# One projection for keys and queries, the mean logit on VectorE, and the last row tile finished from PSUM

## Chip, cores and metric

One core of one Trainium2 chip. The metric is the device time of one launch in microseconds. The kernel is a program with its own instruction list for each engine: TensorE (PE), VectorE (DVE), ScalarE (ACT), GpSimd (POOL) and SyncE (SP), which here only issues DMAs. The engines meet through semaphores alone.

## What is computed

Inputs are x (4096 x 256) and a dense 4096 x 4096 adjacency matrix that is mostly zero, with weights W1 (256 x 64), W2 (64 x 64), W3 (256 x 64), U1, U2, U3 (two of 256 x 256 each), gamma and beta. All is fp32.

```python
h = maximum(layernorm(x), 0)
S = adj + eye;  Rf = S / S.sum(axis=1, keepdims);  Rb = S / S.sum(axis=0)[:, None]
Xf = Xb = Xa = h;  Z = 0
for s in range(2):
    logits = Xa @ W1 @ W2 @ (Xa @ W3).T                 # 4096 x 4096
    A = softmax over the smallest set of each row's largest logits whose softmax sum reaches 0.9
    Xf = Rf @ Xf;  Xb = Rb @ Xb;  Xa = A @ Xa
    Z = Z + Xf @ U1[s] + Xb @ U2[s] + Xa @ U3[s]
Y = h + Z
return x + layernorm(Y) * gamma + beta
```

## The kernel before

**Tiling.** The 4096 rows are 32 row tiles (T) of 128, spread over the partitions. Logits of a tile are 128 x 4096 and lie in one of three buffers (BUFS) of `probs`. A column group is 512 columns, so there are eight (NGROUP), each of four row tiles (GROUP). x is loaded and normalised in four parts (PARTS) of eight tiles.

**Stages.** They run one after the other, with overlaps at the seams.
1. Start (to 64.50 us). SP loads x in four DMAs of 1 MB. For each part VectorE makes the statistics (`part_stats`, L961) and the scale and shift (`part_affine`), with a square root on ScalarE between them; ScalarE then normalises all eight tiles of the part (`normalise`, L561). TensorE transposes four tiles into a group (L749), ScalarE copies the transposed columns (`transposed`, L544), and `project` makes the keys (L760) and the queries (L765) with two separate pairs of fp32 products into separate banks. Keys and queries are each split in a high part rounded by ScalarE (L550, L552) and a low part that VectorE subtracts (`k_low` L989, `q_low` L1005), so that the logits come from two fast products. The key weights are loaded twice side by side, so keys stand on both partition halves, high in one and low in the other; queries are doubled likewise. Queries go to DRAM and come back a tile at a time (`load_q`, one 128 KB DMA per tile).
2. Logits of tiles 0 to 2 (`logit_rows`, L791 and L792), adjacency products of tiles 0 to 2 (`adj_piece`, L805), the first choice of entries (to 133 us).
3. Step 1, 32 tiles (133 to 1230 us). For a tile TensorE transposes the masked weights (L817), multiplies the transposed blocks with the nodes (`weighted`, L828), makes an adjacency product ahead (L805) and the logits of the tile three ahead. ScalarE runs passes over a tile's 4096 exponentials, which bracket the cut (`search_pass`, L599 to L634), and copies transposed blocks (L643). VectorE moves logits from PSUM (`evacuate`, L1030), narrows the cut (`find_cut`), takes the eight largest of each of 16 segments below the bracket's upper end (L1202, L1207) and masks (`mask`). GpSimd adds up columns of the adjacency matrix.
4. Projections of step 2 (1230 to 1267 us), like those of the start but from `big`, with the key weights loaded again.
5. Values (to 1495 us): each tile's three results are multiplied with U (L886), scaled and moved by VectorE for the first rows (`value_rows`, L1066 to L1071) and by ScalarE for the rest.
6. Step 2, 32 tiles (1495 to 3012 us), with more adjacency work per tile. A tile's result goes through ScalarE (`new_rows`, L651), GpSimd (`add_attended`, L479), VectorE (`row_stats`, L1055), GpSimd (`spread`, L485 to L491), ScalarE (`inverse_std`, L656 and L658) and GpSimd (`write_rows`, L497 to L505), and SP stores it (L325).
7. Tail: tiles 30 and 31 pass through that chain.

**The mean logit.** ScalarE's first guess of a tile's cut (L603) needs each row's mean logit. Before, VectorE sums the keys over the columns (L993, then `sum_keys`, L998 and L999), TensorE multiplies each tile's queries with that sum (`key_mean`, L772 and L773, two products of two columns) right behind the tile's last weighted products and ScalarE reads them out (`read_means`, L584). This happens for three tiles up front and for 29 in each step's tiles.

**The order of the work** is written out by hand: each engine runs its list in program order. On VectorE a tile is `choose(t + 1)`, with the first half of the evacuation of tile t + 3 between the maxima and the rest, then `row_stats` (step 2), then the second half of that evacuation, then the adjacency sums. Before the first tile of step 1 its order is: evacuations of tiles 0 to 2, `read_adj(0)`, `read_adj(1)`, `choose(0, 0)`, `read_adj(2)`. A `read_adj` waits for the adjacency product of its tile and frees TensorE's bank for the next.

**The full search.** If a row's threshold is not among the eight largest of its segment, a flag sends VectorE into `resolve` (L1302 on), which repeats passes over the whole tile.

The order of GpSimd's list at the end is: `add_attended(31)`, `write_rows(30)`, `spread(31)`, `write_rows(31)`. SP stores tile 30, waits for it, loads the rows of x for tile 31 and stores tile 31.

## Time and profile before

| | us |
|---|---|
| runs | 3036.2, 3038.48, 3035.68 |
| median | 3036.2 |
| the profiled execution, time | 3034.77 |
| the profiled execution, span | 3032.8 |
| TensorE busy | 2954.4 (97%) |
| VectorE busy | 2555.9 (84%) |
| ScalarE busy | 2227.7 (73%) |
| GpSimd busy | 1037.7 (34%) |

The span is the time from the first to the last recorded work of the profiled execution; its own time is 2 us longer. The mean granted clock of TensorE over it is 0.991. Busy shares are averages over stages with different limits: the seams between stages are where TensorE waits.

### The profile page before, as it was taken

Reading aid. Unit: us, or ns where it says so; the run is one execution under the profiler, and the core shown is the slowest. Engines: PE = TensorE matmul, PEld = TensorE weight load, DVE = VectorE, ACT = ScalarE, POOL = GpSimd, SP = SyncE. Lnnn points to the kernel's source line nnn. Section 1 sums busy time; section 2 is a strip of 40 time slices with the busy share of each in tenths; the row PEclk is TensorE's granted clock in tenths of the full one; section 3 lists DMA queues with packets and bytes.
Section 4 is the critical chain, followed back from the end, with each engine's and each line's share of the span. In section 5 each row is a group of like instructions: output and inputs, shape, how many; then the busy total and the mean of one; then the engine's idle time right before and its main releaser. Section 6 shows DMA issues by size and latency. Waiting matters only on the chain.

```text
span 3032.8 us, 40771 instructions
## 1 busy us (share of the span) xinstructions
PE 2954.4 (97%) x12164; PEld 2093.7 (69%) x12164; DVE 2555.9 (84%) x7930; ACT 2227.7 (73%) x3108; POOL 1037.7 (34%) x1535
## 2 busy tenths in 40 slices
PE   6899999999999998999999999999999999999997
PEld 4688888888888886544466666666666666666665
DVE  5688888888888887346299999999999999999995
ACT  5788778888778886394478787877778787877771
POOL 0645545445554440035213222222223222222323
PEclk9999999999999998999999999999999999999999
DMA  5322222222222220200211121111111121111110
GB/s 164 95 66 64 64 64 67 64 67 63 67 64 66 63 64 12 69 19 23 62 47 56 50 60 53 56 53 57 54 55 57 50 60 53 56 53 56 53 51 28
DMA packets 126024, 177.81 MB, mean 59 GB/s; under 512 B 13232, under 2 KB 60144, under 8 KB 125680
## 3 DMA queue, kind: packets, MB, share of 16 engines
q1 hardware_dynamic: 124896, 173.98, 19.2%
q14 instruction: 248, 2.03, 0.2%
q8 instruction: 96, 1.57, 0.2%
q10 hardware_dynamic: 784, 0.23, 0.0%
HBM read 157.38 MB, written 16.78 MB: 57 GB/s over the span
## 4 chain that ended last, share of the span: by engine, by line
PE 94%; ACT 2%; DVE 2%; issue 1%; POOL 1%; DMA 0%; ACTq 0%; DVEq 0%; POOLq 0%
PE sx L805 43%; PE acc L828 29%; PE tr L817 7%; PE logits L791 4%; PE logits L792 4%; PE sx L886 2%; PE acc L886 2%; PE logits L760 1%; PE logits L765 1%; ACT dump L620 1%; ACT nodes L561 1%; PE tr L867 0%; PE tr L749 0%; DVE shared L1207 0%; DVE scratch L1202 0%
## 5 line engine op out<-in xcount | busy, mean ns | idle before, releaser
L620 ACT ACTIVATE dump<-probs,minus 128x4096 int8<-128x4096 f32 x320 | 1185.1, 3703 | 1.4 <-ACT minus L634 0.7
L828 PE MATMUL acc<-nodes,xt 128*128 128x256 f32 x4096 | 976.2, 381 | 9.2 <-ACT xt L643 8.8
L828 PEld LDWEIGHTS acc<-nodes,xt 128*128 128x128 f32 x4096 | 773.3, 191 | 209.9 <-issue 103.1
L805 PE MATMUL sx<-big,adj_ring 128*128 128x512 f32 x2048 | 915.2, 592 | 1.1 <-issue 0.8
L643 ACT ACTIVATE xt<-tr 128x512 f32<-128x512 f32 x512 | 300.4, 593 | 535.3 <-PE tr L817 499.8
L805 PEld LDWEIGHTS sx<-big,adj_ring 128*128 128x128 f32 x2048 | 372.1, 190 | 387.6 <-issue 387.1
L805 PE MATMUL sx<-nodes,adj_ring 128*128 128x257 f32 x2048 | 481.5, 380 | 1.2 <-DVE rinv L1041 1.2
L426 POOL TENSOR_TENSOR parts<-adj_ring 128x256 f32<-128x256 f32 x256 | 264.1, 1032 | 546.4 <-DMA adj_ring<-adj_t_dram 501.5
L805 PEld LDWEIGHTS sx<-nodes,adj_ring 128*128 128x128 f32 x2048 | 373.4, 190 | 47.9 <-DVE rinv L1041 2.0
L1030 DVE TENSOR_SCALAR_CACHE_REDUCE probs<-logits 128x1024 f32<-128x1024 f32 x256 | 305.2, 1221 | 107.2 <-PE tr L817 85.5
L817 PE MATMUL tr<-ident,probs 128*128 128x128 f32 x2048 | 311.3, 275 | 18.2 <-DVE small L1353 18.2
L1207 DVE MAX8 shared<-scratch 128x8 f32<-128x256 f32 x960 | 319.0, 405 | 0.0
L817 PEld LDWEIGHTS tr<-ident,probs 128*128 128x128 f32 x2048 | 251.2, 141 | 70.8 <-issue 15.1
L1202 DVE SCALAR_TENSOR_TENSOR scratch<-probs,small 128x4096 f32<-128x4096 f32 x64 | 289.8, 4528 | 2.3
L599 ACT ACTIVATE probs<-probs,small 128x4096 f32<-128x4096 f32 x64 | 237.1, 3704 | 1.6 <-DVE small L1034 1.6
L791 PE MATMUL logits<-k_stack,q_tile 128*128 128x512 f32 x512 | 226.5, 442 | 1.5 <-issue 1.5
L1242 DVE MATCH_REPLACE8 scratch<-shared,scratch 128x264 f32<-128x264 f32 x512 | 206.5, 419 | 0.0
L792 PE MATMUL logits<-k_stack,q_tile 128*128 128x512 f32 x512 | 201.4, 393 | 0.0
L485 POOL TENSOR_TENSOR small<-bn 128x1 f32<-128x1 f32 x32 | 6.1, 191 | 506.4 <-DVE bn L1055 506.4
L430 POOL TENSOR_TENSOR parts<-parts 128x128 f32<-128x128 f32 x248 | 170.3, 687 | 19.4
L1332 DVE SCALAR_TENSOR_TENSOR probs<-probs,small 128x4096 f32<-128x4096 f32 x32 | 147.8, 4618 | 0.0
L1161 DVE SCALAR_TENSOR_TENSOR scratch<-probs,bracket 128x4096 f32<-128x4096 f32 x32 | 143.8, 4494 | 1.1
(243 smaller groups left out, 3291.6 us busy)
## 6 DMA issues: line engine op xcount, KB each, us to landing
adj_ring<-adj_t_dram SPq DMA_DIRECT2D x512, 256.0 KB, 2.8
q_dram<-probs SPq DMA_DIRECT2D x32, 256.0 KB, 2.5
q_tile<-q_dram SPq DMA_DIRECT2D x64, 128.0 KB, 2.8
nodes<-x_in_dram SPq DMA_DIRECT2D x4, 1024.0 KB, 10.3
base_dram<-parts SPq DMA_DIRECT2D x32, 128.0 KB, 1.7
parts<-base_dram SPq DMA_DIRECT2D x32, 128.0 KB, 2.2
x_in<-x_in_dram SPq DMA_DIRECT2D x32, 128.0 KB, 2.0
out_dram<-x_in SPq DMA_DIRECT2D x32, 128.0 KB, 3.0
```

The source lines that it names most:

```text
L426: seq(pool.tensor_tensor(out=cols_part[:, :, :], in0=piece[:, :, 0:64], in1=piece[:, :, 64:128], op=ALU.add))
L599: act.activation(probs[:, b, :], probs[:, b, :], ACT.Exp, bias=negmax[:, b:b + 1], scale=-1.0, accum_out=z).then_inc(passes_done, 1)
L620: act.activation(dump[:, :], probs[:, b, :], func, bias=minus[:, e:e + 1], accum_out=into[:, b, e:e + 1]).then_inc(passes_done, 1)
L643: act.activation(xt[:, k % 2, :], tr[:, k % 2, :], ACT.Copy).then_inc(xt_ready, 1)
L791: nc.tensor.matmul(o, q_tile[:, b, 0, :], k_stack[:, cs], start=True, stop=False)
L792: ins = nc.tensor.matmul(o, q_tile[:, b, 1, :], k_stack[:, cs], start=False, stop=True)
L805: ins = nc.tensor.matmul(sx[:, 0:width], adj_ring[:, k % RING, c, :], src[:, ch, 0:width], start=ch == 0, stop=ch == T - 1)
L817: ins = nc.tensor.transpose(tr[:, k % 2, j * P:(j + 1) * P], probs[:, b, (k * TB + j) * P:(k * TB + j + 1) * P], ident[:, :])
L828: ins = nc.tensor.matmul(acc[:, 0:D], xt[:, k % 2, j * P:(j + 1) * P], nodes[:, ch, 0:D], start=ch == 0, stop=ch == T - 1)
L1030: v.tensor_scalar(probs[:, b, k * LW:(k + 1) * LW].rearrange("p (j n) -> p j n", j=2), logits[:, pair, :], -1.0, None, ALU.mult, ALU.min, ...
L1202: q(v.scalar_tensor_tensor(out=window[:, :, 0:SEG], in0=whole, scalar=cut, in1=whole, op0=ALU.is_lt, op1=ALU.mult, accum_out=below))
L1207: v.max(cand[:, 8 * k:8 * k + 8], window[:, k, 0:SEG])
```

## The change

1. x comes in eight DMAs of 512 KB; statistics wait for each four tiles. Statistics of parts 0 and 1 go first. Of each part's eight tiles ScalarE normalises four and VectorE the other four (`part_rows`: a multiply-add and a maximum each). The table for the square root is loaded early, and the roots are issued apart from the normalising.
2. Key and query weights are joined in one operand `w_kq`, so one pair of products per group gives keys on partitions 0 to 63 and queries on 64 to 127. The logits banks rotate over four. ScalarE rounds each on its half and sums the keys as it does so; VectorE makes both low parts and needs no reduction of its own. The queries in DRAM take half the space, and each tile's load is two DMAs of 64 KB to the two partition halves. The doubled weights, and their second load, go; gamma is loaded during step 2's value stage, since its place holds `wq_t` until then.
3. The mean logit: once per step TensorE multiplies the key sum with the transposed query weights (`mean_weights`), which gives a row of 256 weights on all partitions; VectorE copies it (`read_mean_row`) and, per tile, multiplies it with the tile's rows and sums (`mean_of`). In step 1 that stands ahead of the second evacuation of a tile, in step 2 all 32 are made in the value stage. `key_mean` and `read_means` go.
4. `choose(0, 0)` of step 1 comes right behind `read_adj(0)`; `read_adj(1)` is done inside it, behind the maxima.
5. VectorE finishes the last tile from PSUM (`finish_last`), with two small steps on ScalarE; its x is loaded ahead into a free adjacency buffer, and its result leaves from another. GpSimd's last step is `write_rows(30)`; SP stores tile 30, waits for it, and stores tile 31.

The diff, cut to its core:

```diff
@@ sync
-            for k in range(PARTS):
+            for k in range(2 * PARTS):
+                ts = slice(k * GROUP, (k + 1) * GROUP)
                 sp.dma_start(nodes[:, ts, 0:D], x.rearrange("(t p) d -> p t d", p=P)[:, ts, :]).then_inc(x_loaded[k], 16)
...
-                    sp.dma_start(q_tile[:, b, :, :].bitcast(F32), q_dram[s, at(u), :, :, :]).then_inc(q_loaded[b], 16)
+                    for half in range(2):
+                        sp.dma_start(q_tile[half * DA:(half + 1) * DA, b, :, :].bitcast(F32),
+                                     q_dram[s, at(u), :, :, :].rearrange("a p h n -> (a p) h n")).then_inc(q_loaded[b], 16)
...
+                    if s and t == T - 1:
+                        sp.wait_ge(adj_used, 2 * T * NPIECE)
+                        sp.dma_start(x_last, x[(T - 1) * P:T * P, :]).then_inc(x_last_loaded, 16)
                     tile(t, t % BUFS)
             store_rows((T - 2) * P, T - 1, (T - 1) * 16)
-            load_x((T - 1) * P)
-            store_rows((T - 1) * P, T, T * 16)
+            sp.wait_ge(last_ready, 1)
+            sp.dma_start(out[(T - 1) * P:T * P, :], out_last).then_inc(o_stored, 16)
+            sp.wait_ge(o_stored, T * 16)
@@ gpsimd
-            add_attended(T - 1, (T - 1) % BUFS)
             write_rows(T - 2, (T - 2) % BUFS)
-            spread(T - 1)
-            write_rows(T - 1, (T - 1) % BUFS)
@@ scalar
-                act.wait_ge(k_full, G + 1)
-                act.activation(k_stack[:, cs], logits[:, g % 2, :], ACT.Copy).then_inc(k_hi, 1)
-                act.wait_ge(q_full, G + 1)
-                act.activation(q_parts[:, 0, cs].bitcast(F32R), logits[:, 2 + g % 2, :], ACT.Copy).then_inc(q_hi, 1)
+                act.wait_ge(kq_full, G + 1)
+                act.activation(k_stack[0:DA, cs], logits[0:DA, g % 4, :], ACT.Copy,
+                               accum_out=key_sums[:, g:g + 1]).then_inc(k_hi, 1)
+                act.activation(q_parts[DA:P, 0, cs].bitcast(F32R), logits[DA:P, g % 4, :], ACT.Copy).then_inc(q_hi, 1)
...
-                for t in range(k * PER_PART, (k + 1) * PER_PART):
+                for t in range(k * PER_PART, k * PER_PART + GROUP):
                     act.activation(nodes[:, t, 0:D], nodes[:, t, 0:D], ACT.Relu, bias=ln_b[:, t:t + 1],
...
+                    act.wait_ge(mean_ready, means_before(t, s) + 1)
+                    q(act.activation(gain, means[:, at(t)], ACT.Identity, scale=1.0 / N, bias=negmax[:, b:b + 1]))
...
-                        if k == 0 and 0 < t < T - 2:
-                            read_means(s * (T - 2) + t + 1, (b + 2) % BUFS, 1)
...
-            new_rows(1, T - 1, (T - 1) % BUFS)
             inverse_std(T - 2)
-            inverse_std(T - 1)
+            act.wait_ge(last_var, 1)
+            act.activation(last[:, 1:2], last[:, 0:1], ACT.Ln).then_inc(last_log, 1)
+            act.wait_ge(last_log, 1)
+            act.activation(last[:, 2:3], last[:, 1:2], ACT.Exp, scale=-0.5).then_inc(last_root, 1)
@@ tensor
                 for c in range(DC):
-                    ins = nc.tensor.matmul(logits[:, g % 2, :], w3d[:, c, :], group_t[G % 2][:, c, :], start=c == 0, stop=c == DC - 1)
-                ins.then_inc(k_full, 1)
-                if g >= 2:
-                    pe.wait_ge(q_done, G - 1)
-                for c in range(DC):
-                    ins = nc.tensor.matmul(logits[:, 2 + g % 2, :], wq[:, c, :], group_t[G % 2][:, c, :], start=c == 0, stop=c == DC - 1)
-                ins.then_inc(q_full, 1)
+                    ins = nc.tensor.matmul(logits[:, g % 4, :], w_kq[:, c, :], group_t[G % 2][:, c, :], start=c == 0, stop=c == DC - 1)
+                ins.then_inc(kq_full, 1)
+            def mean_weights(s):
+                pe.wait_ge(key_summed, s + 1)
+                nc.tensor.matmul(acc[:, 0:D], key_sum[:, :], wq_t, start=True, stop=True).then_inc(mean_full, 1)
...
-                        if k + 1 == NTB and remain > 3:
-                            pe.wait_ge(q_loaded[b], (nth + 1) * 16 + loads(b, s) * 16)
-                            key_mean(s, b, 0).then_inc(mean_full, 1)
@@ vector
+            def part_rows(k):
+                later = range(k * PER_PART + GROUP, (k + 1) * PER_PART)
+                dve.wait_ge(affine_ready, k + 1)
+                for t in later:
+                    seq.mark(v.tensor_scalar(nodes[:, t, 0:D], nodes[:, t, 0:D], ln_a[:, t:t + 1], ln_b[:, t:t + 1], ALU.mult, ALU.add))
+                seq.wait()
+                for t in later:
+                    v.tensor_scalar(nodes[:, t, 0:D], nodes[:, t, 0:D], 0.0, None, ALU.max).then_inc(h_half, 1)
...
+            def mean_of(s, t):
+                rows = big[:, t, D:2 * D] if s else nodes[:, t, 0:D]
...
+                v.scalar_tensor_tensor(out=window[:, t % NSEG, 0:D], in0=rows, scalar=1.0, in1=mean_row[:, :], op0=ALU.mult,
+                                       op1=ALU.mult, accum_out=means[:, t:t + 1]).then_inc(mean_ready, 1)
+            part_stats(0)
+            part_stats(1)
             for k in range(PARTS):
-                part_stats(k)
                 part_affine(k)
-                if k >= 2:
+                part_rows(k)
+                if k + 2 < PARTS:
+                    part_stats(k + 2)
+                else:
                     group_low(0, k - 2)
...
+                def finish_last():
...
+                    dve.wait_ge(x_last_loaded, 16)
+                    seq.mark(v.tensor_tensor(x_last, x_last, bet[:, :], ALU.add))
+                    dve.wait_ge(sx_read, 2 * T)
+                    dve.wait_ge(xt_used, 2 * T * NTB)
+                    seq(v.scalar_tensor_tensor(out=y_t[b], in0=acc[:, 0:D], scalar=rkept[:, b:b + 1], in1=y_t[b],
+                                               op0=ALU.mult, op1=ALU.add))
+                    seq(v.bn_stats(bn_last, y_t[b]))
...
+                    v.tensor_tensor(var, squares, half, ALU.add).then_inc(last_var, 1)
+                    seq.mark(v.scalar_tensor_tensor(out=y_t[b], in0=y_t[b], scalar=mean, in1=gam[:, :], op0=ALU.subtract, op1=ALU.mult))
...
+                    dve.wait_ge(last_root, 1)
...
+                    v.scalar_tensor_tensor(out=out_last, in0=y_t[b], scalar=half, in1=x_last, op0=ALU.mult,
+                                           op1=ALU.add).then_inc(last_ready, 1)
...
                     if left > 3:
+                        if s == 0:
+                            mean_of(0, t + 3)
                         evacuate(t + 3, b, 1, t)
...
                     read_adj(0)
-                    read_adj(1)
+                    choose(0, 0, lambda: read_adj(1))
+                    read_adj(2)
                 else:
                     for r in range(V_DVE):
                         value_rows(r)
+                        for u in (2 * r + 2, 2 * r + 3):
+                            if u < T:
+                                mean_of(1, u)
...
-                    row_stats(T - 1, (T - 1) % BUFS)
+                    finish_last()
```

## Rows read from the trace of the kernel before

**Rows 1.** The page: shares of the chain that ended last, by engine.
```profile
PE 94%; ACT 2%; DVE 2%; issue 1%; POOL 1%; DMA 0%; ACTq 0%; DVEq 0%; POOLq 0%
```

**Rows 2.** Windows, steps 1, 2: us; busy (count) PE, PEld, DVE, ACT, POOL; clock; DMA; GB/s.
```profile
145.00:1126.00 981.00, 981.00 (x4968) 853.80 (x4966) 849.66 (x2427) 780.49 (x1055) 490.60 (x669) 1.00 0.22 65
1495.00:2955.00 1460.00, 1459.71 (x5330) 917.30 (x5328) 1390.20 (x4608) 1144.00 (x1559) 366.58 (x574) 1.00 0.18 54
```

**Rows 3.** VectorE's waits, 135 to 1155 us: total us, times, longest.
```profile
DVE probs L1030 <- PE tr L817: 85.5, 29, 3.4
```

**Rows 4.** VectorE's waits, 1495 to 2955 us, same columns.
```profile
DVE probs L1030 <- PE logits L792: 12.1, 25, 0.6
```

**Rows 5.** Timeline of the start: start, duration, engine, line, operation, tiles, idle before.
```profile
7.04 2.71 DVE L961 BATCH_NORM_STATS2 parts<-nodes 128x6 f32<-128x256 f32 x8 [5.96 <-DMA nodes<-x_in_dram]
...
13.89 0.20 DVE L977 RECIPROCAL cinv<-rinv 128x8 f32<-128x8 f32 x1 [3.23 <-ACT rinv L558]
...
15.35 4.04 ACT L561 ACTIVATE nodes<-nodes,rinv,ln_a 128x256 f32<-128x256 f32 x8 [1.49 <-DVE rinv L983]
...
64.50 0.47 PE L791 MATMUL logits<-k_stack,q_tile 128*128 128x512 f32 x1 [1.46 <-issue]
```

**Rows 6.** Timeline around the first choice, same columns.
```profile
96.28 0.19 ACT L620 ACTIVATION_READ_ACCUMULATOR dump<-probs,minus 128x1 f32 x1
...
105.71 14.18 PE L805 MATMUL sx<-nodes,adj_ring 128*128 128x257 f32 x64 [0.58 <-DVE rinv L1041]
...
121.36 0.56 DVE L1210 TENSOR_TENSOR small<-small 128x1 f32<-128x1 f32 x1
...
133.47 1.94 PE L817 MATMUL tr<-ident,probs 128*128 128x128 f32 x8 [13.57 <-DVE small L1353]
```

**Rows 7.** Timeline of TensorE and ScalarE in the projections of step 2.
```profile
1236.61 1.04 PE L749 MATMUL tr<-ident,big 128*128 128x128 f32 x8
...
1237.31 1.09 ACT L544 ACTIVATE xt<-tr 128x512 f32<-128x512 f32 x2
...
1237.48 1.88 PE L760 MATMUL logits<-dump,shared 128*128 128x512 f32 x4
...
1240.92 1.04 PE L749 MATMUL tr<-ident,big 128*128 128x128 f32 x8
```

**Rows 8.** Timeline of the tail.
```profile
3011.86 3.63 PE L828 MATMUL acc<-nodes,xt 128*128 128x256 f32 x16
...
3012.06 0.60 ACT L643 ACTIVATE xt<-tr 128x512 f32<-128x512 f32 x1 [1.57 <-PE tr L817]
...
3017.56 0.20 POOL L409 TENSOR_TENSOR pads<-ident 128x1 f32<-128x1 f32 x1
...
3023.67 0.33 SPq L329 DMA_DIRECT2D x_in<-x_in_dram  x1
...
3030.68 0.34 SPq L325 DMA_DIRECT2D out_dram<-x_in  x1
```

**Rows 9.** Timeline of VectorE in the value stage: one scaling from PSUM.
```profile
1294.14 0.48 DVE L1066 TENSOR_SCALAR big<-acc,rinv 128x256 f32<-128x256 f32 x1 [0.57 <-PE acc L886]
```

**Rows 10.** Groups by line and shape: busy us, mean ns of one, idle before.
```profile
L1202 DVE SCALAR_TENSOR_TENSOR scratch<-probs,small 128x4096 f32<-128x4096 f32 x64 | 289.8, 4528 | 2.3
```

**Rows 11.** Timeline of TensorE between two tiles of step 2.
```profile
2075.91 1.89 PE L828 MATMUL acc<-nodes,xt 128*128 128x256 f32 x8
...
2078.08 1.90 PE L828 MATMUL acc<-nodes,xt 128*128 128x256 f32 x8
2079.63 0.35 PE L772 MATMUL acc<-key_sum,q_tile 128*128 128x2 f32 x1
...
2080.44 1.02 PE L805 MATMUL sx<-big,adj_ring 128*128 128x512 f32 x2
```

**Rows 12.** Busy time by stretch, two windows of loading; columns as in rows 2.
```profile
7.00:12.00 5.00, 1.19 (x4) 0.93 (x4) 3.53 (x15) 0.04 (x1) 0.00 (x0) 1.00 1.11 363
15.00:20.00 5.00, 1.97 (x8) 1.57 (x8) 3.71 (x17) 4.65 (x10) 0.00 (x0) 1.00 1.07 390
```

More of the change, by code:

```diff
@@ L160, in build @@
         small = sb("small", [P, 46])
+        x_last = adj_ring[:, 0, 0:2, :].rearrange("p a n -> p (a n)")
+        out_last = adj_ring[:, 1, 0:2, :].rearrange("p a n -> p (a n)")
+        bn_last, last = shared[:, 0:6], shared[:, 8:16]
         part_min = sb("part_min", [P, BUFS, LCH])
@@ L184, in build @@
         sums = sb("sums", [P, BUFS, 2])
-        means = sb("means", [P, 2 * BUFS])
-        key_sums = sb("key_sums", [P, NGROUP + 1])
-        key_sum = sb("key_sum", [P, 2], F32R)
+        means = sb("means", [P, T])
+        key_sums = sb("key_sums", [DA, NGROUP + 1])
+        key_sum = sb("key_sum", [DA, P])
+        wq_t = gam[0:DA, :]
+        mean_row = x_in
         points = sb("points", [P, BUFS, 3])
@@ L361, in _ @@
                     sp.wait_ge(masked, T)
-                    for half in range(2):
-                        sp.dma_start(w3d[:, :, half * DA:(half + 1) * DA],
-                                     W3.rearrange("(c p) n -> p c n", p=P)).then_inc(w_loaded, 16)
                     sp.wait_ge(cols_added, T * NPIECE)
@@ L740, in transpose_group @@
                 G = s * NGROUP + g
[L741 to L742 removed]
+                if s == 0 and g // 2 < PARTS:
+                    pe.wait_ge((h_ready, h_half)[g % 2], (g // 2 + 1) * GROUP)
                 if G:
@@ L1383, in _ @@
                         group_low(1, g)
-                    sum_keys()
+                    sum_keys(1)
                     seq(v.memset(window[:, :, SEG:], 0.0))
+                    read_mean_row(1)
+                    for u in (0, 1):
+                        mean_of(1, u)
                 if s == 0:
@@ L1390, in _ @@
                             dve.wait_ge(q_stored, 32 * (NGROUP - 1))
-                        for half in range(2):
-                            evacuate(u, u, half)
+                        evacuate(u, u, 0)
+                        if u == 0:
+                            read_mean_row(0)
+                        mean_of(0, u)
+                        evacuate(u, u, 1)
                     read_adj(0)
-                    read_adj(1)
+                    choose(0, 0, lambda: read_adj(1))
+                    read_adj(2)
                 else:
```

164 lines of the change are left out of this document (90 added, 74 removed).

## The prediction
> **What bounds the kernel now.** I read the page's chain first, then the busy time by stage, then who waits inside each stage, then the single steps at the seams. The chain that ended last lies 94% on TensorE [rows 1]. By stage that is sharper: over 981 us of step 1 TensorE is busy 981.00, over 1460 us of step 2 it is busy 1459.71, at a granted clock of 1.00 [rows 2]. So inside the steps only TensorE's own work counts, as long as VectorE keeps pace. In step 1 VectorE waits 85.5 us in 29 tiles for TensorE, 2.95 per tile [rows 3]: room. In step 2 the wait for logits is 12.1 us in 25 tiles, about 0.4 per tile over the stage [rows 4]. There VectorE is all but a second bound. Outside the steps TensorE waits: the first logit product starts only at 64.50 [rows 5], the first transposes of weights wait 13.57 for VectorE and start at 133.47 [rows 6], the projections between the steps repeat every 4.31 [rows 7], and the last product ends at 3015.49 while the last store is issued at 3030.68 [rows 8]. The change touches all of these.
>
> **Start, part one: to the first logits.** Before, ScalarE normalises eight row tiles per part in 4.04, after VectorE's 2.71 of statistics and small steps; from the end of the statistics (9.75) to ScalarE's start (15.35) are 5.60, of which 3.23 is VectorE waiting for the root, so about 2.4 of small steps per part, which I split 0.9 before and 1.4 behind the root [rows 5]. After, half a part is VectorE's: four multiply-adds and four maxima of 128x256. No row has this form. The ends: 0.48 as the PSUM-reading scaling of the same width [rows 9], and 0.28, the share of 256 columns in a pass of 4.53 over 4096 [rows 10]; I take 0.34, the statistics' rate (2.71/8), the nearest form on these very rows, so 2.75 per part. VectorE's order then gives: x of half a megabyte lands at about 5 instead of 7.04; two parts of statistics to 12.2; affine(0) 13.9; then rows, statistics, affine in turn: 13.9 + 2.75 + 3.6 + 1.4 = 21.7 for affine(1), 29.4 for affine(2), and with rows(2) and one group's low parts (1.4) 34.9 for affine(3). ScalarE's four rows (2.0) and a short queue end at 38.0. Five groups remain: TensorE's 2.6 each (below) gives 50.3 for the last but its tail; high and low parts 2.7 more: the first logit product at 53.0 instead of 64.50, 11.5 earlier. VectorE's first three parts of rows stand on that path, so the ends of the price move it by −1.4 and +3.4: 51.5 to 56.4.
> The Trainium skill ("VectorE: DVE Perf Modes", the perf-mode tier table) lists scalings from SBUF to SBUF in fp32 at two elements per cycle; by that these eight would be an estimated 0.2 each and the product would start near 50. No row has such an instruction, so the sum stays with 0.34.
>
> **Start, part two: to the first transposes.** Before, VectorE takes in the sums of adjacency tile 1 ahead of its search, so the search starts only at 105.7, though ScalarE's last pass over tile 0 ended at 96.47; it is through its sixteen maxima at 121.36 and done just before 133.47 [rows 6]. After, the search starts when the passes end and tile 1's sums are taken in behind the maxima. Counted from the first logit product: passes end at 31.97 before, some 2.4 later after (the mean row's copy and first mean stand ahead of half of tile 0's evacuation), 34.4; maxima to 50.1 (15.7, as before); taking in the sums 0.55; TensorE's third adjacency tile 14.18 (it can't start sooner, its bank is what was just read); so transposes at 65.6, against 68.97. VectorE's own end, 62.7, is earlier: TensorE is late next. Together 53.0 + 65.6 = 118.6 against 133.47: **gain 14.9**, from 10 (high price, and 1.4 of added waits) to 17.
>
> **Key means inside the steps.** Removed per tile: two narrow products on TensorE and a ScalarE read. With them, from a tile's last eight weighted products to the next block takes 2.36 (2078.08 to 2080.44); the same stretch without them 2.17 (2075.91 to 2078.08) [rows 11]. The product's own 0.35 lies partly beside others, so 0.19 counts, for 29 tiles in each step: **5.5 per step**. Bounds: zero (next transposes or VectorE late instead) and 0.25 × 29 = 7.3. Added in step 1: one product-and-sum over 128x256 on VectorE per tile. The same operation over 4096 columns takes 4.53, in proportion 0.28 [rows 10]; the scaling of equal width 0.48 [rows 9]; I take 0.5, the upper end. It fits six times into 2.95 [rows 3] and costs nothing; without that cover it would be 14.5. It stands ahead of the second evacuation of a tile, so the next logits' bank frees 0.5 later, within the same slack. ScalarE's first guess waits for this mean, which is ready well before its pass. In step 2 nothing is put into VectorE's tiles. Splitting the query load in two 64 KB halves adds an issue on the sync queue per tile; nothing else in step 1 or 2 waits there in the rows, so nil.
>
> **Projections between the steps.** A group takes 4.31, of which two pairs of products take 3.44 (1237.48 to 1240.92), so 1.72 a pair [rows 7]. With one pair 2.59. ScalarE's work per group, two copies (1.09 for both) and two of the same width, is 2.2, and VectorE's falls by one reduction: TensorE still bounds. Six periods of 1.65 to 1.72, and 2.15 at the last group whose chain loses a pair and a reduction: **12.1**, bounds 10 to 13.5.
>
> **Value stage.** Two means per value row are put on VectorE, 0.9 to 1.0, against waits like the 0.57 ahead of a scaling [rows 9]; early rows with an evacuation have a little less than that free, later ones more. I charge **−0.7**, bounds 0 and −3 (two tenths for each of 15 rows).
>
> **Tail.** Before, TensorE ends at 3015.49, GpSimd works through two tiles in turn, the last store goes at 3030.68 and the profile ends at 3032.8, 2.1 later [rows 8]. After, VectorE finishes from PSUM: scaling-and-add and statistics, 0.9; small dependent steps with two of ScalarE's, 1.6; product and sum 0.9: about 3018.9. But the sync queue first stores tile 30. Its GpSimd steps to the stored block took 3017.56 to 3023.67, 6.1; they now start when ScalarE, done with its last copy at 3012.66, has made the root, 3013.1: stored at 3019.2. The last store goes at about 3019.3, the end is 3021.4: **gain 11.3**, 9 to 12.5. The x of the last tile is loaded long before; were it late, 2 us.
>
> **Sum.** 14.9 + 5.5 + 12.1 − 0.7 + 5.5 + 11.3 = 48.6. The profiled execution took 3034.77 (span 3032.8): 2986.2. The median of the runs is 1.4 above the profiled one, so 2987.6.
>
> **Rivals.**
> VectorE bounds the start: rows at 0.48 or waits between its dependent steps put the first logit product at 57 or 58; 4 to 6 less gain: 2992 to 2994. For it: VectorE's chain is the longest there. Against: the half rows of ScalarE run beside it. 0.10.
> VectorE bounds step 2: with 0.4 of waits per tile [rows 4], any shift of an evacuation makes the 0.19 vanish: 2993. Against: nothing is added in those tiles. 0.07.
> Smaller loads of x: if the eight half-megabyte pieces came in more slowly than four of one, a quarter more time (my choice) on the 11.5 us that 4 MB take at the rate seen, the start would move by some 3: 2990.6. Against it the windows: 363 GB/s while the large pieces were coming, 390 while pieces of 256 KB and below were [rows 12]. 0.03. The Trainium skill ("DMA: Bandwidth & Descriptors", section Bandwidth) states that loads should be batched to 1 MiB or more for three quarters of the peak; by that rule this edit loses, and the trace does not bear it out.
> Slower: a tile falls into the full search. The mean logit, now rounded otherwise, sets ScalarE's first guess; if for one row the threshold is not among the eight largest of its segment, VectorE runs some twelve more passes over all 4096 columns. At 4.53 each [rows 10] that is 54 for one tile, nearly all on the path, since VectorE has 3 free in a tile: 3042. One such tile decides the sign. Now none occurs: no line of that search has an instruction in the trace, while the pass ahead of the maxima runs 64 times, once per tile and step [rows 10]. 0.04.
> No change: the edits do what they say but their stages are re-bound by what I haven't named: 3036. 0.02.
>
> **How the numbers follow.** The forecast 0.74, rivals 0.10, 0.07, 0.03, 0.04, 0.02. The bounds, with the start (−5, +2), step 2 and step 1 (−5.5, +2 each), projections (−2, +1.4), value stage (−2.3) and tail (−2.3, +1.2) not all falling the same way, reach about 8 below and 13 above; that takes in the three smaller rivals. Range 2979 to 3001. About 0.2% (6 us) is what a measurement of this kernel can tell from no change; faster by more 0.94, same 0.02, slower 0.04.
>
> **What would show it.** First logit product near 53, first transposes near 118.6 with TensorE's third adjacency tile right ahead; groups 2.6 apart in the projections; 2.17 where 2.36 stood; VectorE still waiting over 2 per tile in step 1 and about 0.4 to 0.2 in step 2; last store near 3019.3 less the gains before it. It is wrong if VectorE is busy without a wait to the first logits, if tiles of step 1 get no shorter, or if any instruction of the full search appears.

## The result

The changed kernel takes 2988.32 us (median of four runs, 2986.72 to 2989.35) where the kernel before takes 3036.02: a ratio of 0.9841, 95% interval 0.9824 to 0.9858. The forecast was 2987.6. Its profiled execution has a span of 2987.2 against 3032.8, so 45.6 us are to be found by stage; the forecast's sum was 48.6. Most terms came out within one microsecond, and two seams cost more than was put down for them.

The page of the changed kernel shows the same picture as before: the chain that ended last lies on TensorE, and GpSimd's 1% of it is rounded to 0%. First the chain's shares, then busy time by stretch in both steps (us, then busy us and instructions of TensorE, its weight loads, VectorE, ScalarE and GpSimd, granted clock, DMA share, GB/s), then what VectorE waited for in step 1 and in step 2 (us in total, times, longest).

```profile
PE 94%; ACT 2%; DVE 2%; issue 1%; DMA 0%; POOL 0%; SPq 0%; DVEq 0%; ACTq 0%; POOLq 0%
```
```profile
132.00:1113.00 981.00, 981.00 (x4939) 851.21 (x4938) 866.32 (x2509) 783.61 (x1038) 500.22 (x683) 1.00 0.20 65
1500.00:2900.00 1400.00, 1400.00 (x5080) 877.01 (x5079) 1342.32 (x4409) 1095.47 (x1467) 374.74 (x564) 1.00 0.17 55
```
```profile
DVE probs L1056 <- PE tr L826: 67.4, 28, 2.8
...
DVE probs L1056 <- PE logits L801: 1.5, 4, 0.4
```

Both steps are still TensorE's [rows 2]. VectorE's waits in step 1 are 2.4 per tile where they were 2.95 [rows 3]: most of the difference is the mean that it took over. In step 2 they fell from 12.1 to 1.5 [rows 4], although it got nothing to do there: TensorE became faster, and VectorE's room went with that (with the narrow products put back, in e1 below, the same wait is 10.1 again).

The stages are cut where TensorE turns to something new, at six places; the seventh cut is the end of the span. Three of the places in the kernel before are in [rows 5, 6, 8]; the other three are these: the first transposes of the projections, the first value product and the first transposes of step 2.

```profile
1230.36 1.06 PE L749 MATMUL tr<-ident,big 128*128 128x128 f32 x8 [0.72 <-issue]
...
1269.84 1.98 PE L886 MATMUL sx<-u_all,xt 128*128 128x512 f32 x4 [0.25 <-ACT xt L665]
...
1494.29 1.04 PE L817 MATMUL tr<-ident,probs 128*128 128x128 f32 x8
```

The timeline of TensorE in the changed kernel at the same six places (start, duration, line, tiles, idle before; at the first value product also the next one):

```profile
52.49 0.47 PE L800 MATMUL logits<-k_stack,q_tile 128*128 128x512 f32 x1 [2.95 <-DVE k_stack L1009]
...
120.65 1.03 PE L826 MATMUL tr<-ident,probs 128*128 128x128 f32 x8
...
1211.08 1.06 PE L770 MATMUL tr<-ident,big 128*128 128x128 f32 x8 [0.61 <-issue]
...
1238.85 3.29 PE L892 MATMUL sx<-u_all,xt 128*128 128x512 f32 x4
1241.97 1.88 PE L892 MATMUL acc<-u_all,xt 128*128 128x512 f32 x4
...
1465.39 1.04 PE L826 MATMUL tr<-ident,probs 128*128 128x128 f32 x8
...
2977.17 3.63 PE L837 MATMUL acc<-nodes,xt 128*128 128x256 f32 x16
```

| stage | before | after | gain | forecast |
|---|---|---|---|---|
| start to first logit product | 64.50 | 52.49 | 12.01 | 11.5 |
| to the first transposes | 68.97 | 68.16 | 0.81 | 3.4 |
| step 1 | 1096.89 | 1090.43 | 6.46 | 5.5 |
| projections to the first value product | 39.48 | 27.77 | 11.71 | 12.1 |
| values and first adjacency tile | 224.45 | 226.54 | −2.09 | −0.7 |
| step 2 to the last sixteen products | 1517.57 | 1511.78 | 5.79 | 5.5 |
| from there to the end of the span | 20.94 | 10.03 | 10.91 | 11.3 |
| sum | 3032.80 | 2987.20 | 45.60 | 48.6 |

### The profile page after: what moved, and what is told of

The parts are those of the page before. It is cut to its first block, busy times and chain, and to the rows that moved or that the text cites. A ratio compares the mean times of both kernels' runs of the same rounds, so it can differ in the third digit from the quotient of the medians.

```text
span 2987.2 us, 40593 instructions
## 1 busy us (share of the span) xinstructions
PE 2921.8 (98%) x11978; PEld 2067.4 (69%) x11978; DVE 2591.3 (87%) x8090; ACT 2217.6 (74%) x3047; POOL 1046.9 (35%) x1519
## 4 chain that ended last, share of the span: by engine, by line
PE 94%; ACT 2%; DVE 2%; issue 1%; DMA 0%; POOL 0%; SPq 0%; DVEq 0%; ACTq 0%; POOLq 0%
PE sx L814 44%; PE acc L837 29%; PE tr L826 7%; PE logits L801 4%; PE logits L800 4%; PE sx L892 2%; PE acc L892 2%; ACT dump L640 1%; PE logits L782 1%; PE tr L770 0%; PE tr L873 0%; ACT probs L618 0%; DVE shared L1262 0%; DVE scratch L1257 0%; DVE parts L970 0%
## 5 line engine op out<-in xcount | busy, mean ns | idle before, releaser
L1056 DVE TENSOR_SCALAR_CACHE_REDUCE probs<-logits 128x1024 f32<-128x1024 f32 x256 | 304.7, 1219 | 76.7 <-PE tr L826 67.4
L1257 DVE SCALAR_TENSOR_TENSOR scratch<-probs,small 128x4096 f32<-128x4096 f32 x64 | 288.0, 4500 | 2.3
L450 POOL TENSOR_TENSOR parts<-parts 128x128 f32<-128x128 f32 x248 | 178.8, 721 | 19.4
```

The source lines that it names most:

```text
L1056: v.tensor_scalar(probs[:, b, k * LW:(k + 1) * LW].rearrange("p (j n) -> p j n", j=2), logits[:, pair, :], -1.0, None, ALU.mult, ALU.min, ...
L1257: q(v.scalar_tensor_tensor(out=window[:, :, 0:SEG], in0=whole, scalar=cut, in1=whole, op0=ALU.is_lt, op1=ALU.mult, accum_out=below))
```

## The experiments

All are the changed kernel with one thing altered (e9 the same thing at three places, e12 three things). The table gives each one's median, its ratio to the kernel before (runs on the same chip, 95% interval), and the stages of its profiled execution, cut as above: L to the first logit product, C to the first transposes, S1, P to the first value product, V, S2, E to the end.

| kernel | us | ratio | L | C | S1 | P | V | S2 | E |
|---|---|---|---|---|---|---|---|---|---|
| changed | 2988.32 | 0.9841 (0.9824 to 0.9858) | 52.49 | 68.16 | 1090.43 | 27.77 | 226.54 | 1511.78 | 10.03 |
| e1_products_back | 2998.49 | 0.9873 (0.9856 to 0.9889) | 52.44 | 67.58 | 1095.61 | 28.28 | 225.24 | 1517.57 | 10.08 |
| e2_vector_step2 | 3015.18 | 0.9929 (0.9913 to 0.9946) | 52.97 | 67.56 | 1089.07 | 28.54 | 224.98 | 1539.18 | 10.10 |
| e3_vector_step1 | 2996.66 | 0.9878 (0.9852 to 0.9903) | 52.59 | 67.63 | 1089.34 | 28.69 | 226.55 | 1511.77 | 10.13 |
| e4_pair_twice | 3010.25 | 0.9925 (0.9899 to 0.9951) | 60.52 | 69.61 | 1089.26 | 41.39 | 225.50 | 1511.77 | 10.05 |
| e5_old_tail | 2998.70 | 0.9891 (0.9865 to 0.9917) | 52.28 | 69.47 | 1089.08 | 28.33 | 225.21 | 1511.77 | 20.76 |
| e6_sums_first | 2996.02 | 0.9865 (0.9849 to 0.9882) | 52.41 | 71.17 | 1092.62 | 27.77 | 226.80 | 1528.03 | 10.10 |
| e7_four_loads | 2990.43 | 0.9858 (0.9842 to 0.9875) | 53.91 | 69.52 | 1089.43 | 28.53 | 224.99 | 1511.77 | 10.05 |
| e8_rows_on_scalar | 2992.00 | 0.9861 (0.9838 to 0.9883) | 54.73 | 69.33 | 1089.33 | 28.70 | 226.51 | 1511.77 | 10.13 |
| e9_no_idle | 2995.35 | 0.9864 (0.9849 to 0.9879) | 53.90 | 71.48 | 1090.47 | 31.16 | 224.55 | 1511.77 | 10.07 |
| e10_mean_later | 2986.28 | 0.9834 (0.9819 to 0.9849) | 52.57 | 64.94 | 1090.66 | 27.78 | 226.72 | 1511.77 | 10.06 |
| e11_sums_before_maxima | 2984.32 | 0.9827 (0.9812 to 0.9842) | 52.23 | 64.03 | 1090.47 | 28.16 | 225.42 | 1519.87 | 10.02 |
| e12_all_three | 2990.05 | 0.9842 (0.9828 to 0.9855) | 53.86 | 60.35 | 1090.85 | 31.17 | 224.54 | 1517.37 | 10.06 |

Where a stage is unaltered, L lies between 52.2 and 53.0, C between 67.6 and 69.6, S1 between 1089.1 and 1090.5, P between 27.8 and 28.7 and V between 225.0 and 226.8; S2 repeats to a hundredth where TensorE sets it. So a stage by itself tells more than the whole, but a difference under 2 in C or V tells little without its rows.

### Is the step TensorE's, and what is a key mean worth

```diff
@@ weighted, tensor
+                if more:
...
+                    nc.tensor.matmul(acc[:, D:D + 2], q_tile[:, b, 0, :], k_stack[:, 0:2], start=True, stop=False)
+                    ins = nc.tensor.matmul(acc[:, D:D + 2], q_tile[:, b, 1, :], k_stack[:, 0:2], start=False, stop=True)
                 ins.then_inc(xt_used, 1)
```

> The changed kernel with two narrow TensorE products (two columns each) put back behind the last weighted products of 29 tiles per step; nobody reads them. Theory (TensorE sets the length of both steps): 0.19 to 0.22 per tile, so the stretch from the first transposes to the projections grows from 1090.4 by 5.5 to 6.5 and step 2 from 1511.8 (first transposes to the last sixteen products) by 5.5 to 6; total about 2999.5. Rival (VectorE, left with 1.5 us of waits, sets step 2): step 2 grows by less than 2, total about 2994.

Step 2 is 1517.57 again, to the hundredth that of the kernel before, so the two narrow products alone are its gain of 5.79: 0.20 for each of 29 tiles. Step 1 grows by 5.18, 0.18 per tile, and by up to 6.5 against the shortest unaltered one. VectorE's wait for logits in step 2 is back as well:

```profile
DVE probs L1061 <- PE logits L801: 10.1, 22, 0.8
```

The rival is out: VectorE did not set step 2 in these executions. But it is close, as the next run shows.

```diff
@@ tile, vector (e2: s == 1, once; e3: s == 0, four times)
                     if left > 3:
+                        if s == 1:
+                            seq(v.scalar_tensor_tensor(out=window[:, 0, 0:D], in0=nodes[:, 0, 0:D], scalar=1.0, in1=nodes[:, 1, 0:D],
+                                                       op0=ALU.mult, op1=ALU.mult, accum_out=shared[:, 0:1]))
```

> The changed kernel with one more VectorE product-and-sum over 128x256 in each of 29 tiles of step 2, where the means of step 1 stand; its result is not used. Theory (VectorE is all but a second bound there, 1.5 us of waits in all): each costs its 0.5 to 0.6, so 13 to 16 in step 2, total about 3002. Rival (the waits that show are not the room that there is, TensorE alone sets the step): under 3.

> The changed kernel with four more VectorE products-and-sums over 128x256 in each of 29 tiles of step 1, ahead of the tile's mean; their results are not used. Theory (VectorE waits 67 us in 28 tiles, 2.4 each, so this much is covered): four times 0.5 to 0.6 is 2.0 to 2.4 per tile, step 1 grows by 0 to 5. Rival (work ahead of the second evacuation is on the path, since TensorE's next logits wait for the bank that it frees): 58 to 70 more.

In step 2 one such instruction, 0.41 and 0.08 for its sum, makes the step 27.4 longer, 0.94 per tile: twice its own price and above what was expected. TensorE now waits there for VectorE's sums, 25 times. Here short waits do mean that there is no room. In step 1 four of them, 0.55 to 0.67 each, left the profiled execution as it was (1089.34), with VectorE's waits for the transposes down from 67.4 in 28 tiles to 1.5 in 2: the room of 2.4 per tile is real, and four fill it to the brim. Two other executions of this kernel took 3003 and 3007. No profile shows where: e4, e5, e7 and e8, which add nothing to step 1, have one execution each that is 8 to 18 longer than their median, so it is open whether step 1 ran over.

### What the start and the projections owe to which edit

```diff
@@ project, tensor (e4)
-                for c in range(DC):
+                for c in (0, 1, 0, 1):
                     ins = nc.tensor.matmul(logits[:, g % 4, :], w_kq[:, c, :], group_t[G % 2][:, c, :], ...
@@ sync (e7): x in PARTS pieces of PER_PART tiles, statistics wait for whole parts
-            for k in range(2 * PARTS):
+            for k in range(PARTS):
...
@@ scalar and vector (e8)
-                for t in range(k * PER_PART, k * PER_PART + GROUP):
+                for t in range(k * PER_PART, (k + 1) * PER_PART):
...
-                part_rows(k)
```

> The changed kernel with the joint pair of projection products made twice per group. Theory (TensorE bounds the groups): 1.72 more per group, 12 to 14 between the steps (from the first transposes of the projections to those of the values, now 26.4), and 5 to 9 at the start (the five groups behind the last statistics); total about 3007. Rival (ScalarE's copies, 2.2 per group, or VectorE's chain bound the groups): under 6 at either place.

> The changed kernel with x loaded in four DMAs of 1 MB. Theory (the pieces only decide when the first statistics start): statistics start at about 7.0 instead of 5.05, the first logit product 1.5 to 2 later than 52.49, total about 2990. Rival (larger pieces bring x in faster as a whole, VectorE's later parts wait less): no later, or up to 1 earlier.

> The changed kernel with all eight tiles of a part normalised by ScalarE, as before; order of the statistics, early roots and joint projection as in the change. Theory (the joint projection and the order of the statistics made most of the start's gain; VectorE's half of the rows is nearly balanced by delaying its later statistics): ScalarE's last rows end at about 36.5 instead of 35.6, first logit product 0.5 to 1.5 later than 52.49, total about 2989.5. Rival (ScalarE's rows were what set the start, and the half that VectorE took is the gain): 4 times 2.0, so 6 to 8 later, total about 2995.

The second pair costs 13.6 between the steps and 8.0 at the start: TensorE bounds the groups, and joining the operands is the largest single part of the change. Four large loads make the start 1.4 longer, all rows on ScalarE 2.2 longer. 8.0, 1.4 and 2.2 are 11.7 of the 12.0 by which the start shortened; that single prices add up like this is no proof that nothing else counts, since the order of the statistics and the early roots were not taken back. In the run with four loads the first statistics start at 6.77 and nothing is caught up, so the smaller pieces are worth their 1.4. All rows on ScalarE cost 2.2, between the 0.5 to 1.5 of the theory and the 6 to 8 of the rival: ScalarE's longer rows hold TensorE up once more, by 1.97 ahead of its transposes at 37.45, and not in every part.

### The tail

> The changed kernel with the tail of before: ScalarE, GpSimd, VectorE and GpSimd again finish the last tile, its x is loaded behind the store of tile 30. Theory (the two tiles' GpSimd steps in a row set the old tail): from the last sixteen weighted products to the end of the span 20.9 instead of 10.0, total about 2999. Rival (much of the tail's gain came from an earlier state of the queues or of GpSimd at that point): 12 to 17 instead of 20.9.

20.76 from the last sixteen products to the end, against 10.03: the tail's 10.7 hang on these edits and on nothing ahead of them. What VectorE's finish and what the earlier load of x are worth by themselves was not measured. The changed tail, VectorE's finish and the two stores:

```profile
2978.43 0.19 POOL L429 TENSOR_TENSOR pads<-ident 128x1 f32<-128x1 f32 x1 [3.30 <-ACT small L678]
...
2980.90 0.48 DVE L1091 SCALAR_TENSOR_TENSOR parts<-acc,small,parts 128x256 f32<-128x256 f32 x1 [15.14 <-PE acc L837]
...
2981.88 0.69 DVE L1094 TENSOR_TENSOR shared<-shared 128x1 f32<-128x1 f32 x1
...
2982.58 0.34 SPq L343 DMA_DIRECT2D out_dram<-x_in  x1
...
2984.59 0.48 DVE L1107 SCALAR_TENSOR_TENSOR adj_ring<-parts,shared,adj_ring 128x256 f32<-128x256 f32 x1
2985.16 0.34 SPq L419 DMA_DIRECT2D out_dram<-adj_ring  x1
```

The last store goes when VectorE is done (2985.07), not when tile 30's store has landed.

### The first choice, and the clock behind a wait

```diff
@@ e6
-                    choose(0, 0, lambda: read_adj(1))
+                    read_adj(1)
+                    choose(0, 0)
@@ e10
                         evacuate(u, u, 0)
+                        evacuate(u, u, 1)
                         if u == 0:
                             read_mean_row(0)
                         mean_of(0, u)
-                        evacuate(u, u, 1)
@@ e11: isolate calls between() ahead of the sixteen maxima in choose(0, 0)
```

> The changed kernel with the order of before at the first choice: VectorE takes in the sums of adjacency tile 1 ahead of the search. Theory (the search then starts at 96.7 instead of 89.0 and ends at 123.4, while TensorE's third adjacency tile is through by 112 to 113): the first transposes come at 123.5 to 124 instead of 120.65, with TensorE idle before them, so about 3 later; and as before they run at the lower granted clock, which adds about 1 in step 1. Total about 2992. Rival (the order is worth what the search's earlier start shows): 7 to 8 later.

> The changed kernel with the mean row's copy and the first means behind the whole evacuation of their tile instead of in its middle. Theory (VectorE stands 3.9 in that copy's wait while the second half of tile 0's logits is there, and ScalarE needs the mean only behind its first pass): ScalarE's first pass starts 9 to 9.6 behind the first logit product instead of 11.9 (10.2 in other runs), the first transposes come 2 to 2.7 earlier, total about 2986. Rival (the second half of the logits is what is late): no change.

> The changed kernel with the sums of adjacency tile 1 taken in ahead of the sixteen maxima of the first choice instead of behind them. Theory (the third adjacency tile, which waits for that, is what the first transposes wait for; VectorE's own end is 5 earlier): the third tile starts 46.9 to 47.1 behind the first logit product instead of 52.6, and VectorE is late next: first transposes at 63.5 to 64.5 instead of 68.2, total about 2984.5. Rival (the first transposes follow VectorE's choice alone): under 1 earlier.

The old order is 3.0 later (C 71.17), and step 1 behind it 2.2 longer: the reorder is worth about that and not the rival's 7 to 8, since TensorE's third adjacency tile is late next. Given how unaltered stages repeat, the 3.0 are good to some 1.5. With the mean row behind the evacuation ScalarE's first pass starts 7.39 behind the first logit product, as in the kernel before (71.89 less 64.50), where the change had 11.93 and the theory 9 to 9.6: C is 3.2 shorter. With the sums ahead of the maxima C is 4.1 shorter, and VectorE's own end is the last thing waited for:

```profile
99.34 15.86 PE L814 MATMUL sx<-nodes,adj_ring 128*128 128x257 f32 x64 [3.60 <-DVE rinv L1067]
116.26 1.06 PE L826 MATMUL tr<-ident,probs 128*128 128x128 f32 x8 [1.05 <-DVE small L1411]
```

```diff
@@ e9, tensor: ahead of the first logit products; 18 ahead of the third adjacency tile, 8 ahead of the mean weights of step 2
+            for _ in range(6):
+                nc.tensor.matmul(sx[:, :], w_kq[:, 0, :], group_t[0][:, 0, :], start=True, stop=True)
             pe.wait_ge(k_done, NGROUP)
```

> The changed kernel with TensorE products that nobody reads put where it waits: 6 before the first logit products, 18 before the third adjacency tile, 8 before the mean weights of step 2. Theory (what the forecast left out is the lower granted clock behind these waits of 2.95, 8.9 and 3.43): the first adjacency products behind the first logits take 1.9 instead of 2.9 and ScalarE's first pass starts 10 to 10.5 behind the first logit product instead of 11.9; the third adjacency tile takes 14.2 instead of 15.8 (up to 17.2 in the other runs); the first value product is 1.8 to 1.9 ahead of the second instead of 3.1. Together 4 to 6 off, total about 2983.5. Rival (these blocks were longer for their operands, just loaded or just written): no change of these rows, total as before or some 1 more.

The unread products were sized wrongly: each takes 0.87, not 0.43 (18 took 15.61), so they outlasted the waits and the kernel as a whole lost 7. The rows that they were made for changed as the theory says. First the changed kernel, TensorE's timeline at the first adjacency products and the third adjacency tile (its first value product stands in the timeline of the result), then the granted clock (the column behind the busy times) at these two and the first value product:

```profile
55.04 2.91 PE L814 MATMUL sx<-nodes,adj_ring 128*128 128x257 f32 x8
...
105.06 15.75 PE L814 MATMUL sx<-nodes,adj_ring 128*128 128x257 f32 x64 [8.90 <-DVE rinv L1067]
```
```profile
52.00:60.00 8.00, 7.51 (x25) 5.88 (x26) 3.22 (x7) 0.17 (x1) 0.00 (x0) 0.79 0.34 90
...
105.00:121.00 16.00, 15.94 (x68) 13.64 (x69) 10.30 (x35) 8.15 (x7) 9.70 (x12) 0.90 0.35 113
...
1237.00:1242.00 5.00, 5.00 (x15) 2.61 (x16) 1.20 (x5) 1.19 (x2) 0.00 (x0) 0.66 0.32 85
```

And the same with products in the waits:

```profile
56.15 1.90 PE L814 MATMUL sx<-nodes,adj_ring 128*128 128x257 f32 x8
...
111.46 14.08 PE L814 MATMUL sx<-nodes,adj_ring 128*128 128x257 f32 x64
...
1247.01 1.98 PE L892 MATMUL sx<-u_all,xt 128*128 128x512 f32 x4 [0.25 <-ACT xt L685]
1248.83 1.88 PE L892 MATMUL acc<-u_all,xt 128*128 128x512 f32 x4
```
```profile
54.00:60.00 6.00, 6.00 (x27) 4.58 (x26) 2.38 (x4) 0.00 (x0) 0.00 (x0) 1.00 0.21 65
...
112.00:126.00 14.00, 14.00 (x69) 12.21 (x68) 4.31 (x5) 1.42 (x2) 7.73 (x14) 1.00 0.46 150
...
1245.00:1251.00 6.00, 5.75 (x21) 2.99 (x21) 2.33 (x8) 1.09 (x2) 0.84 (x2) 1.00 0.08 23
```

2.91 becomes 1.90, 15.75 becomes 14.08, the first value product's 3.12 (to the start of the next) becomes 1.82, and V is 224.55 with all means in it, that of the kernel before. The granted clock goes to 1.00 with it, so it is the clock behind the wait. The rival, operands just loaded or written, does not fit the logit products beside these either: in the changed kernel they go from 0.40 to 0.63 and back within one row tile, from the same two tensors, between 53.5 and 58.0.

> The changed kernel with the three edits together: the unread products (5 instead of 18 before the third adjacency tile), the mean row behind the evacuation, the sums ahead of the maxima. Theory: the first transposes at 60.5 to 62 behind the first logit product instead of 68.2, 1.3 less ahead of the values, total about 2979.5, the later steps as they were. Rival (an earlier start of the first choice is given back, since ScalarE's passes over tile 1 or GpSimd's columns then hold step 1): step 1 longer by what the choice is shorter, total 2987 to 2989.

The total misses the theory's 2979.5. C comes out as the theory says (60.35), and step 1 is no longer for it, so nothing is given back there. But L and P grow by 1.4 and 3.4 through the oversized products, and step 2 is VectorE's in the profiled execution; the total is no better than the change. The two orders, each alone and without unread products, came out lower: 2984.32 and 2986.28 against 2988.32. That is less than the 6 us that a measurement of this kernel can tell, so neither is shown to be faster as a whole, but each has a shorter C to show for it. Both orders together without the products were not run.

### Step 2 when VectorE sets it

Nothing of step 2 is altered in e6, e11 and e12, yet in their profiled executions it took 1528.03, 1519.87 and 1517.37 instead of 1511.77. The other executions of e6 took 2994.4 to 2996.3 against this one's 3010.78, so it comes and goes. In e6's TensorE is no longer busy throughout, and it waits for VectorE's sums (first its windows, then its waits, then two of VectorE's instructions by line and shape, mean ns behind the comma):

```profile
1500.00:2900.00 1400.00, 1390.85 (x5022) 868.10 (x5021) 1343.35 (x4375) 1084.54 (x1449) 291.04 (x554) 1.00 0.17 54
```
```profile
PE sx L814 <- DVE parts L1075: 9.1, 21, 0.9
```
```profile
L1191 DVE SCALAR_TENSOR_TENSOR small<-bracket 128x1 f32<-128x1 f32 x28 | 14.8, 529 | 0.9
L1138 DVE TENSOR_TENSOR at_points<-at_points,points 128x3 f32<-128x3 f32 x28 | 14.7, 526 | 1.0
```

The same two in the changed kernel's execution:

```profile
L1191 DVE SCALAR_TENSOR_TENSOR small<-bracket 128x1 f32<-128x1 f32 x28 | 5.2, 185 | 1.0
...
L1138 DVE TENSOR_TENSOR at_points<-at_points,points 128x3 f32<-128x3 f32 x28 | 4.5, 162 | 1.0
```

Instructions of one to three columns take 0.53 instead of 0.16 to 0.19. In e6's timeline they lie beside GpSimd's:

```profile
2057.89 0.73 POOL L499 TENSOR_TENSOR parts<-parts 128x256 f32<-128x256 f32 x1 [1.55 <-ACT parts L671]
2058.11 0.53 DVE L1137 TENSOR_SCALAR at_points<-signs 128x3 f32<-128x3 f32 x1
2058.58 0.73 POOL L517 TENSOR_TENSOR x_in<-x_in,bet 128x256 f32<-128x256 f32 x1
2058.68 0.65 DVE L1138 TENSOR_TENSOR at_points<-at_points,points 128x3 f32<-128x3 f32 x1
```

Which of VectorE's steps meet GpSimd's shifts with the phase of the two: in the changed kernel's execution it is other ones that are long. There the loss falls on GpSimd. Its product with gamma (L524) takes 4.74 on average where it takes 1.13 in e6, because it starts just behind one of VectorE's passes over 4096 columns and ends just behind its end. First two groups of step 2, the changed kernel's and e6's, then the changed kernel's timeline:

```profile
L524 POOL TENSOR_TENSOR parts<-parts,gam 128x256 f32<-128x256 f32 x28 | 132.7, 4738 | 2.3
...
L524 POOL TENSOR_TENSOR parts<-parts,gam 128x256 f32<-128x256 f32 x27 | 30.4, 1127 | 2.2
```
```profile
2011.42 4.48 DVE L1257 SCALAR_TENSOR_TENSOR scratch<-probs,small 128x4096 f32<-128x4096 f32 x1
2011.71 4.79 POOL L524 TENSOR_TENSOR parts<-parts,gam 128x256 f32<-128x256 f32 x1
```

This goes with the length of step 2 in every profiled execution: where TensorE sets the step, that product averages 4.28 to 4.75; in e12, e11 and e6 it is 3.41, 3.00 and 1.13 while the step grows by 5.6, 8.1 and 16.3. When GpSimd comes first, VectorE pays, and with VectorE the step. What brings one phase or the other about was not settled. In e2 the product averages 0.89 and the same small instructions are long as in e6, so part of the 27.4 there is this phase and not the added instruction; the shares were not measured apart.

## Why the prediction was right, step by step

The median came out 0.7 above the forecast, and part of that closeness is luck. The profiled execution took 2989.35 for a forecast 2986.2: it lies 1.0 above the median of its kernel, where the profiled one of the kernel before lies 1.4 below. By stage, 3.0 of the 48.6 are missing.

**The start** came out at 52.49 for 53.0, with errors that cancel: the price of the groups was right, the path ahead of them was not. Statistics began at 5.05 (5 was put down), the scales were ready at 13.91, 21.12, 28.33 and 33.57 (13.9, 21.7, 29.4, 34.9). A part's rows were 2.3, not 2.75: the multiply-add was at the statistics' rate, 0.345, the maximum shorter, 0.22.

```profile
28.33 1.38 DVE L999 TENSOR_SCALAR nodes<-nodes,ln_a,rinv 128x256 f32<-128x256 f32 x4
29.75 0.90 DVE L1002 TENSOR_SCALAR nodes<-nodes 128x256 f32<-128x256 f32 x4
...
33.57 2.54 DVE L999 TENSOR_SCALAR nodes<-nodes,ln_a,rinv 128x256 f32<-128x256 f32 x4
33.68 0.89 POOL L446 TENSOR_TENSOR parts<-adj_ring 128x256 f32<-128x256 f32 x1 [32.13 <-DVE rinv L992]
```

The last part's took nearly twice that, beside GpSimd's first sums, but neither half of it was on the path. TensorE has no wait between 31.66 and the end of the groups at 49.53: its last five groups hang on the third part's scales and on ScalarE's rows and copy behind them, not on the fourth part's rows, which the forecast had end at 38.0.

```profile
31.66 1.94 PE L770 MATMUL tr<-ident,nodes 128*128 128x128 f32 x8 [4.58 <-ACT xt L562]
33.39 3.48 PE L782 MATMUL logits<-xt,parts 128*128 128x512 f32 x4
36.90 1.06 PE L770 MATMUL tr<-ident,nodes 128*128 128x128 f32 x8
```

The first of the five takes 5.24, the next three 2.6 to 2.75: the granted clock is 0.53 from 31 to 37, behind that wait of 4.58, and 1.00 from 37 to 45. So the groups began 6.3 earlier than put down and ended only 0.8 earlier: 2.6 went to the lower clock, a term that the forecast did not have, and 1.7 to the pair of products of the group before, which was still to come. In e7 the third part's scales are 1.42 later, and so is the first logit product.

The Trainium skill ("VectorE: DVE Perf Modes", the perf-mode tier table) has such scalings at two elements per cycle. The maximum agrees with the estimate of 0.2 made from it; the multiply-add with a scale and a shift per partition, at 0.345, does not.

**To the first transposes** the step failed that put the delay of ScalarE's first pass at 2.4. It priced the copy and the mean, not their wait: VectorE stood 3.94 for a product that TensorE makes behind an adjacency piece, and that piece ran at the lower clock. 36.5 to the end of the passes instead of 34.4, and then 15.6 from the third tile's start to the transposes instead of 14.18, are 3.5. Only 2.6 are missing in the table, because the forecast's own terms (34.4, 15.7, 0.55 and 14.18) add up to 64.8 and not to the 65.6 that it carried on with. That TensorE's tile, not VectorE's choice, is late next was right: e11 moved it and e6 moved it back.

**Key means.** 0.19 was the right size (0.20 and 0.18); the 0.35 that the first product's row shows [rows 11] would have been nearly twice that. Step 1 gained 1 more, which is within the 1.4 by which it repeats. A likely part of it: before, its first transposes followed a wait of 13.57 and took 1.94 [rows 6], now 1.03. e6, which brings the wait back, has the 1.94 and a step 1 longer by 2.2. The cover for the mean on VectorE held (e3).

**Projections**: 2.66 on average where 2.59 was put down, 11.71 for 12.1.

**Values**: −0.7 for the means was the wrong cause. e9 has the means and the stage of the kernel before, 224.55 against 224.45, so they are covered to a tenth. Of the loss of 2.1, 1.3 is the first value product at the lower clock, behind the wait of 3.43 for the key sum. The other 0.8 comes 40 to 58 into the stage, where TensorE waits 1.91 instead of 1.09 for one of ScalarE's copies; e1, e2, e4, e5, e7 and e11 have that wait too and, less their first product's excess, are back to the 224.45 within a tenth. So these 0.8 stay open.

**Tail**: 10.91 for 11.3. VectorE's finish took 4.3 from TensorE's end instead of 3.4 and so came out last instead of the sync queue; its first small step took 0.69 beside GpSimd.

**The rivals.** VectorE as the bound of the start did not come: it waits for ScalarE in every group at the end of the start. VectorE as the bound of step 2, at 0.07, was priced as a lost gain of 5.5; where it shows, in single executions, it costs 5.6 to 16.3, as much as the gain or more. No instruction of the full search appears. The loads in smaller pieces gained, which was not a term of the sum but lay inside one.

## What to carry to other kernels

At a seam, price not only the work that is moved ahead of the critical chain but also what that work itself waits for, and let the chain's own input (here the minimum that ScalarE needs) go first. Where rows show a lower granted clock behind a wait of TensorE, price that wait and the slower products behind it. When two engines both have almost no waits left, read the room that is left after the change as well as before it: what one gains makes the other the next bound. And when one engine's step is long beside another's, look at both, since the one that pays can change from one execution to the next.

## What the runs showed of the hardware

The granted clock of TensorE was 0.79 in the stretch behind a wait of 2.95, 0.90 behind one of 8.90 and 0.66 behind one of 3.43, and 1.00 in all three with products in the wait. These are averages over a stretch; in the first 2 us of the first value product alone it was 0.50, the lower level, 1.2 against 2.4 GHz. The same wait does not always cost the same: behind 3.43 the first value product took 2.26 to 3.57 in the changed kernel and its variants, and 1.82 without the wait. The Trainium skill ("TensorE: Matmul & The Clock Gate", Part 1) says that an idle TensorE falls to the lower clock; by that a wait is paid again in the products behind it, a term that the prediction did not have, and the traces agree.

VectorE's smallest instructions go from 0.16 to 0.5 and more beside GpSimd's of 256 columns, and GpSimd's product of 256 columns (L524), 0.73 when it goes first, takes 4.79 when it starts 0.29 behind a pass of VectorE. The Trainium skill ("SBUF — State Buffer", Who interferes with whom) states that a VectorE instruction with two inputs in SBUF contends with a GpSimd instruction that reads SBUF, and that the one that comes second waits. The trace agrees for L1138, with two inputs (0.65), and for L524 behind L1257, whose two inputs are both the logits of a tile (4.79); L1137, with one, is long as well (0.53).
